# Causal row maxima: units of one full PSUM bank, a plain maximum, and the diagonal mask added in place

### Which function is being tuned?

```python
q, k, v = x @ w_q.T, x @ w_k.T, x @ w_v.T          # 16 heads of 16
scores = jnp.einsum('bhqd,bhkd->bhqk', qh, kh) * hd ** (-0.5)
scores = jnp.where(causal, scores, jnp.float32(-1000000000.0))
attn = jax.nn.softmax(scores, axis=-1)
out = jnp.einsum('bhqk,bhkd->bhqd', attn, vh)
```

### What was edited?

The 48 units of a group, each one head and 128, 256, 384 or 512 keys, become 36 units that all fill a bank with 512 columns. For each tile of 128 queries there is one unit with the diagonal 128x128 blocks of all four heads (8 in a group); the keys left of the diagonal are covered by units of one head and four key blocks (16), of two heads and two blocks each (8), and of four heads and one block each (4). Only the diagonal units get a mask: VectorE adds it in place in PSUM. Then, for every unit, a plain `tensor_reduce` along the free axis writes one maximum for each head into a slot; a further small `tensor_reduce` over four slots forms the row maxima, twice in a group. The number of first-pass matmuls of a group is 80 instead of 48, with the same 18,432 columns. The prices in `timeline` are changed too.

```diff
-UNITS = [(qt, h, k0, min(k0 + CW, (qt + 1) * P))
-         for qt in range(BT) for h in range(GH) for k0 in range(0, (qt + 1) * P, CW)]
+def score_units():
+    out = []
+    for qt in range(BT):
+        out.append((qt, 0, GH, qt, 1, 3))
+        four, two, one = qt // 4 * 4, qt % 4 // 2 * 2, qt % 2
+        out += [(qt, h, 1, 0, 4, 0) for h in range(GH) if four]
+        out += [(qt, h, 2, four, 2, 1) for h in range(0, GH, 2) if two]
+        out += [(qt, 0, GH, four + two, 1, 2)] * one
+    return out
...
-PE_COL, DVE_COL, DVE_STEP, ACT_COL, ACT_STEP, POOL_MASK, HOP = 0.42, 1.05, 70, 0.72, 180, 350, 60
+PE_COL, DVE_DIAG, DVE_UNIT, ACT_COL, ACT_STEP, POOL_MASK, HOP = 0.42, 690, 690, 0.84, 170, 350, 60
...
-        mask = sb("mask", [P, S], BF16)
+        mask = sb("mask", [P, GH, P], BF16)
...
-                s = ring_at[ring_bank(n)][:, 0:k1 - k0]
-                col = (qt // CT + k0 // CW) * MX + h * CT + qt % CT
+                s = ring_at[ring_bank(n)][:, :].rearrange("p (h k) -> p h k", h=nh)
+                col = qt // CT * MX + h * CT + qt % CT
                 dve.wait_ge(s_ready.sem, s_ready.after(G * NU + u))
-                apart(dve)
-                dve.tensor_tensor_reduce(out=s, in0=s, in1=mask[:, S - qt * P - P + k0:S - qt * P - P + k1], scale=1.0,
-                                         scalar=-3.0e38, op0=ALU.add, op1=ALU.max,
-                                         accum_out=rmx[:, g % 2, col:col + 1]).then_inc(ring_free.sem, 1)
-                if u == NU - 1:
+                if slot == 3:
+                    d = G * BT + qt
+                    dve.tensor_tensor(s, s, mask[:, :, :], ALU.add).then_inc(causal_max.sem, 1)
+                    dve.wait_ge(causal_max.sem, causal_max.after(d))
+                dve.tensor_reduce(part_mx[:, g % 2, col:col + (nh - 1) * CT + 1:CT, slot], s, AX.X,
+                                  ALU.max).then_inc(ring_free.sem, 1)
+                if u in (NU0 - 1, NU - 1):
+                    i = int(u == NU - 1)
                     dve.wait_ge(ring_free.sem, done)
-                    h1 = rmx[:, g % 2, MX:2 * MX]
-                    dve.tensor_tensor(h1, h1, rmx[:, g % 2, 2 * MX:3 * MX], ALU.max).then_inc(mx_both.sem, 1)
+                    if not first(G) and not first(G - 1):
+                        dve.wait_ge(mT_ready.sem, mT_ready.after(2 * (G - 2) + i))
+                    cols = slice(i * MX, (i + 1) * MX)
+                    dve.tensor_reduce(rmx[:, g % 2, cols], part_mx[:, g % 2, cols, :], AX.X,
+                                      ALU.max).then_inc(mx_done.sem, 1)
...
-                pe.matmul(s[:, 0:k1 - k0], Q[g][0:PARTS, qt // CT, h, qt % CT * P:(qt % CT + 1) * P],
-                          K[g][0:PARTS, h, k0:k1], start=True, stop=True).then_inc(s_ready.sem, 1)
+                for j in range(nh):
+                    last = pe.matmul(s[:, j * nk * P:(j + 1) * nk * P],
+                                     Q[g][0:PARTS, qt // CT, h0 + j, qt % CT * P:(qt % CT + 1) * P],
+                                     K[g][0:PARTS, h0 + j, kt * P:(kt + nk) * P], start=True, stop=True)
+                last.then_inc(s_ready.sem, 1)
```

More of the change, by code:

```diff
@@ L85 @@
 NDIAG = sum(q[3] for q in QUADS)
-UNITS = [(qt, h, k0, min(k0 + CW, (qt + 1) * P))
-         for qt in range(BT) for h in range(GH) for k0 in range(0, (qt + 1) * P, CW)]
+def score_units():
[7 more added lines that the diff above has]
+    return out
+UNITS = score_units()
 NU = len(UNITS)
-NU0 = CT * GH
+NU0 = sum(u[0] < CT for u in UNITS)
 MX = CT * GH
+SLOTS = 4
 def after_groups(b, g, k):
@@ L128, in timeline @@
     out, units, dealt, walked = [], 0, 0, 0
-    all1 = sum(UNITS[u][3] - UNITS[u][2] for _, u in walk1)
+    all1 = len(walk1) * CW
     t = dve = act = pool = o_free = 0
@@ L151, in timeline @@
             ahead, u = walk1[units]
-            w = UNITS[u][3] - UNITS[u][2]
-            t = max(t, ring[-RING]) + w * PE_COL
-            dve = max(dve, t + HOP) + w * DVE_COL + DVE_STEP
+            t = max(t, ring[-RING]) + CW * PE_COL
+            dve = max(dve, t + HOP) + DVE_UNIT + (DVE_DIAG if UNITS[u][5] == 3 else 0)
             ring.append(dve + HOP)
             out.append(("scores1", ahead, u))
-            units, dealt = units + 1, dealt + w
+            units, dealt = units + 1, dealt + CW
             if units == min(NU - NU0 + RING, len(walk1)):
@@ L339, in build @@
             slot(0)
-            rmx = sb("rmx", [P, 2, 3 * MX], F32, r)
+            part_mx = sb("part_mx", [P, 2, 2 * MX, SLOTS], F32, r)
+            rmx = sb("rmx", [P, 2, 2 * MX], F32, r)
             mx_rest = sb("mx_rest", [CT * GH, 2, P], F32, r)
@@ L412, in build @@
         s_ready, ring_free = Tally(sem("s_ready")), Tally(sem("ring_free"))
-        mx_both = Tally(sem("mx_both"))
+        slots_ok, mx_done = sem("slots_ok"), Tally(sem("mx_done"))
+        causal_max = Tally(sem("causal_max"))
         st_ready, p_done = Tally(sem("st_ready")), Tally(sem("p_done"), 2)
@@ L803, in _ @@
             pool.memset(ident[:, :], 0.0).then_inc(ident_ok, 1)
-            pool.memset(mask[:, :], 0.0).then_inc(ident_ok, 1)
+            pool.memset(mask[:, :, :], 0.0).then_inc(ident_ok, 1)
             pool.memset(mean_w[:, :], 1.0 / S).then_inc(consts, 1)
@@ L808, in _ @@
                                pattern=[[-1, P]], channel_multiplier=1).then_inc(consts, 1)
-            tri = mask[:, S - P:S]
-            pool.affine_select(out=tri, in_=tri, compare_op=ALU.is_ge, fill=MASKED, base=0,
-                               pattern=[[-1, P]], channel_multiplier=1).then_inc(consts, 1)
+            pool.affine_select(out=mask[:, :, :], in_=mask[:, :, :], compare_op=ALU.is_ge, fill=MASKED, base=0,
+                               pattern=[[0, GH], [-1, P]], channel_multiplier=1).then_inc(consts, 1)
             pool.wait_ge(consts, 4)
@@ L1226, in row_max @@
                 G = b * GROUPS + g
-                qt, h, k0, k1 = UNITS[u]
-                s = ring_at[ring_bank(n)][:, 0:k1 - k0]
-                col = (qt // CT + k0 // CW) * MX + h * CT + qt % CT
+                qt, h, nh, _, _, slot = UNITS[u]
+                s = ring_at[ring_bank(n)][:, :].rearrange("p (h k) -> p h k", h=nh)
+                col = qt // CT * MX + h * CT + qt % CT
                 dve.wait_ge(s_ready.sem, s_ready.after(G * NU + u))
-                if u == 0 and not first(G) and not first(G - 1):
-                    dve.wait_ge(mT_ready.sem, mT_ready.after(2 * G - 3))
-                apart(dve)
-                dve.tensor_tensor_reduce(out=s, in0=s, in1=mask[:, S - qt * P - P + k0:S - qt * P - P + k1], scale=1.0,
-                                         scalar=-3.0e38, op0=ALU.add, op1=ALU.max,
-                                         accum_out=rmx[:, g % 2, col:col + 1]).then_inc(ring_free.sem, 1)
-                if u == NU - 1:
-                    dve.wait_ge(ring_free.sem, done)
-                    h1 = rmx[:, g % 2, MX:2 * MX]
-                    dve.tensor_tensor(h1, h1, rmx[:, g % 2, 2 * MX:3 * MX], ALU.max).then_inc(mx_both.sem, 1)
+                if slot == 3:
[6 more added lines that the diff above has]
+                    i = int(u == NU - 1)
+                    dve.wait_ge(ring_free.sem, done)
+                    if not first(G) and not first(G - 1):
[3 more added lines that the diff above has]
+                                      ALU.max).then_inc(mx_done.sem, 1)
             def core_maxrows(b, g, i, n):
@@ L1296, in start @@
                         core_maxrows(0, *a, n)
+            dve.memset(part_mx[:, :, :, :], -3.0e38).then_inc(slots_ok, 1)
+            dve.wait_ge(slots_ok, 1)
             for t in range(BT):
@@ L1424, in scores1 @@
             def scores1(b, g, u, s):
-                qt, h, k0, k1 = UNITS[u]
+                qt, h0, nh, kt, nk, _ = UNITS[u]
                 if u == 0:
                     pe.wait_ge(stack_in[g].sem, stack_in[g].after(b))
-                pe.matmul(s[:, 0:k1 - k0], Q[g][0:PARTS, qt // CT, h, qt % CT * P:(qt % CT + 1) * P],
-                          K[g][0:PARTS, h, k0:k1], start=True, stop=True).then_inc(s_ready.sem, 1)
+                for j in range(nh):
[3 more added lines that the diff above has]
+                last.then_inc(s_ready.sem, 1)
             def scores2(b, g, i, pair):
@@ L1462, in core_maxrows @@
             def core_maxrows(b, g, i, s):
-                if i:
-                    pe.wait_ge(mx_both.sem, mx_both.after(b * GROUPS + g))
+                pe.wait_ge(mx_done.sem, mx_done.after(2 * (b * GROUPS + g) + i))
                 pe.transpose(s[0:MX, 0:P], rmx[:, g % 2, i * MX:(i + 1) * MX], ident[:, :]).then_inc(mT_ready.sem, 1)
```

### What does the profiler show before the change?

One profiled execution on the slowest core, in us unless ns is written; L12 is line 12 of the kernel. 1 busy time (PEld: TensorE's weight loads), 2 busy tenths in 40 slices (PEclk: granted clock), 3 DMA queues, 4 the chain that ended last, 5 costly groups with the idle time before them and its releaser, 6 DMA issues.

```text
span 1378.8 us, 26704 instructions
## 1 busy us (share of the span) xinstructions
PE 1278.7 (93%) x7656; PEld 848.6 (62%) x7656; DVE 839.8 (61%) x2511; ACT 570.8 (41%) x916; POOL 395.8 (29%) x559
## 2 busy tenths in 40 slices
PE   7999999987988998799999989999988999999998
PEld 5888888875766763233333333333333788888887
DVE  5433333445776769699979979998981333333332
ACT  4222332443343220456556656665656432222222
POOL 3333333323233224122222222222222332223233
PEclk9999999998999996799999999999999999999999
DMA  8000000004224726634343543555000111100100
GB/s 275 1 0 0 0 0 0 1 8 145 81 80 129 152 77 95 91 71 71 71 72 74 89 81 64 84 83 86 14 10 24 39 30 30 30 19 27 30 15 17
DMA packets 90208, 78.15 MB, mean 57 GB/s; under 512 B 27904, under 2 KB 79104, under 8 KB 89856
## 3 DMA queue, kind: packets, MB, share of 16 engines
q1 hardware_dynamic: 90112, 76.98, 26.0%
HBM read 47.19 MB, written 29.36 MB: 56 GB/s over the span
## 4 chain that ended last, share of the span: by engine, by line
PE 76%; DVE 11%; issue 8%; ACT 2%; DMA 1%; DVEq 1%; SPq 1%; POOL 0%; POOLq 0%; ACTq 0%
PE big L486 33%; PE bank L512 13%; PE bank L1458 8%; PE bank L1429 8%; PE big L1443 7%; PE bank L486 5%; DVE bank L1235 4%; DVE rmx L1235 2%; PE bank L467 2%; ACT PT L1032 1%; DVE X L1193 1%; DVE xn L457 1%; DMA Vg<-v_groups 1%; PE bank L1467 1%; PE bank L528 0%
## 5 line engine op out<-in xcount | busy, mean ns | idle before, releaser
L1235 DVE CUSTOM_DVE_ANT_0 bank<-bank,mask 128x512 f32<-128x512 f32 (+3 forms) x768 | 408.1, 586 | 58.2 <-PE bank L1429 53.1
L1032 ACT ACTIVATE PT<-big 128x1024 f32<-128x1024 f32 (+3 forms) x384 | 292.6, 811 | 260.1 <-PE big L1443 259.6
L646 POOL TENSOR_TENSOR gT_l<-gated,gT_h 128x512 fp32r<-128x512 f32 x128 | 167.3, 1307 | 361.8 <-ACT gT_h L561 361.2
L1429 PE MATMUL bank<-K,Q 96*128 96x512 bf16 (+3 forms) x768 | 230.8, 343 | 15.4 <-DVE Lg L1265 5.2
L602 DVE TENSOR_TENSOR gated<-silu,big 128x512 f32<-128x512 f32 x128 | 88.0, 687 | 227.3 <-PE big L486 214.0
L880 POOL TENSOR_SCALAR_AFFINE_SELECT PT<-PT 128x256 f32<-128x256 f32 x256 | 102.9, 405 | 362.2 <-ACT PT L1032 359.6
L1443 PE MATMUL big<-Q,K 99*128 99x512 bf16 (+3 forms) x768 | 188.4, 332 | 18.1 <-issue 14.1
L567 ACT ACTIVATE silu<-big 128x512 f32<-128x512 f32 x128 | 76.5, 598 | 288.0 <-PE big L486 288.0
L1429 PEld LDWEIGHTS bank<-K,Q 96*128 96x128 bf16 x768 | 69.2, 98 | 192.9 <-DVE rmx L1235 144.6
L1458 PE MATMUL bank<-PT,Vg 128*32 128x512 f32 (+3 forms) x1536 | 167.8, 507 | 1.6 <-ACT PT L1032 1.3
L512 PE MATMUL bank<-wd_h,gT_h 128*128 128x256 f32 x512 | 145.3, 284 | 0.4 <-POOL gT_l L646 0.4
(11 more groups left out here) (148 smaller groups left out, 1932.7 us busy)
## 6 DMA issues: line engine op xcount, KB each, us to landing
Q<-q_parts SPq DMA_DIRECT2D x192, 64.0 KB, 4.3
K<-k_parts SPq DMA_DIRECT2D x96, 128.0 KB, 4.6
v_groups<-va SPq DMA_DIRECT2D x32, 256.0 KB, 3.0
Vg<-v_groups SPq DMA_DIRECT2D x16, 512.0 KB, 6.3
X<-in_x SPq DMA_DIRECT2D x8, 512.0 KB, 9.4
o_groups<-Lg SPq DMA_DIRECT2D x16, 256.0 KB, 2.1
o_in<-o_groups SPq DMA_DIRECT2D x32, 128.0 KB, 2.5
out<-X SPq DMA_DIRECT2D x8, 512.0 KB, 2.9
```

Of the source, the lines that this page charges most:

```text
L646: pool.tensor_tensor(gT[1][:, j, :], gated[:, j % 2, :], gT[0][:, j, :].bitcast(F32), ALU.subtract).then_inc(f.lo_done.sem, 1)
L1032: act.activation(PT[:, h0:h0 + 2, 0:w], st[:, :, 0:w], ACT.Exp, scale=SCALE).then_inc(p_done.sem, 1)
L1235: dve.tensor_tensor_reduce(out=s, in0=s, in1=mask[:, S - qt * P - P + k0:S - qt * P - P + k1], scale=1.0, scalar=-3.0e38, op0=ALU.add, op1 ...
L1429: pe.matmul(s[:, 0:k1 - k0], Q[g][0:PARTS, qt // CT, h, qt % CT * P:(qt % CT + 1) * P], K[g][0:PARTS, h, k0:k1], start=True, stop=True).th ...
```

### How long did it take before?

| | |
|---|---|
| time, median of 3 | 1380.5 us (1379.51 to 1381.58) |
| span of the profiled execution | 1378.8 us |
| TensorE matmul busy | 1278.7 us (93%) |
| VectorE busy | 839.8 us (61%) |
| ScalarE busy | 570.8 us (41%) |
| masked maximum, 768 units | 408.1 us busy, and 108.8 us for its accumulator reads |
| first-pass matmuls, 768 | 230.8 us busy |

### What was predicted before the run?

VectorE's time per group was taken as what counts: 27.7 for 25.0 us plus 0.4 for reductions, about 3.1 us more, 50 us over 16 groups. Half hidden in idle time, about 25 us showing: 1405 us, range 1382 to 1436.

### Faster or slower?

Run time went up by 4.0%.

The changed kernel takes 1437.2 us (1435.3 to 1437.6, 4 runs) against 1381.0 us (1379.5 to 1384.0) for the kernel before in the same measurement: a ratio of 1.040, 95% interval 1.039 to 1.042. It is 56 us slower; I had forecast 25 us. The profiled executions span 1435.7 and 1378.8 us.

A forecast was written before the change was run, and what follows sets the result against it.

The forecast's parts named there:

- The direction: Whole kernel: the change makes it slower, chance 0.80, against 0.13 for faster and 0.07 for the same.
- VectorE's added work: Attention core: VectorE's units cost 27.7 us a group in place of 25.0; with small reductions about 3.1 us more.
- the small reductions: VectorE, in each group: the two reductions over the slots add some 0.4 us net.
- About half of it goes into idle time that is there now: Attention core: VectorE's present idle time takes about half of the added 50 us; about 25 us show at the end.
- full, even units would starve VectorE less: Attention core: full, even units leave VectorE waiting less than the short ones did; reason given for the half hidden.
- the 32 extra weight loads of a group would mostly hide: TensorE, in each group: its columns stay the same and the 32 added weight loads mostly don't show.
- a full clock: Attention core: TensorE's clock is full in the profiled stretch before the change; no change of it was priced.
- The way to the other side: Attention core: TensorE's order bounds; three-bank ring is better served by 36 even units, VectorE fits gaps; 1368 us; faster 0.13.

### Why was the prediction wrong?

The direction was right. The size was not: +25 us forecast, +56 us measured.

**The main cause is the order of the work on TensorE and VectorE that the change brought with it, not the changed instructions by themselves.** The change also raised VectorE's prices in the build-time model that fixes this order. The model then charges VectorE 36 x 0.69 + 8 x 0.69 = 30.4 us for a group's units, where the starts in the trace give 27.4; in the kernel before it charged 22.7 us against the 25.0 worked out from the trace. With VectorE believed to be that slow, first-pass units are dealt out late, and the last four of a turn (the steps from one group to the next) are left behind the output transpose, where TensorE has no second-pass work to do beside them. The changed kernel with VectorE's two prices set to the measured 0.60 and 0.72 us, and nothing else changed, took 1382.9 us against 1380.0 for the kernel before: 54 of the 56 us gone. With just those four units moved back behind the transpose it took 1441.2 us, though about 3 us a batch of that was a wait for ScalarE that the changed kernel doesn't have. The kernel before, with only VectorE's prices raised 1.22 times, took 1413.0 us. So the order alone costs 33 us with the old instructions and 54 us with the new ones. What it costs depends on how much VectorE has to do: with the mask additions left out, the kernels in the order of the change and in the one with corrected prices lie 27 us apart (1383.4 and 1355.9 us).

**VectorE's added work: mechanism right, size somewhat high.** I had put 27.7 us for the maxima and additions of a group in place of 25.0; the starts give 27.4, which is 38 us over 16 groups. With the small reductions I had 50 us. VectorE's busy time rose by 8.4 us a batch, 34 us in four.

**"About half of it goes into idle time that is there now": the step that failed.** I took the idle time as a reserve that the added work would fill, and wrote that full, even units would starve VectorE less. VectorE's idle time rose instead, from 15.6 to 21.0 us a batch. With the corrected prices it fell to 8.5 us (121.0 busy of 129.4), and the batch took the time of before: the reserve was there, and within a batch it took all of the added work, not half, but only in an order that puts units beside TensorE's other work. The new prices stood in the diff; I treated the order as given and put the change of it at nothing, without a reason.

**TensorE: only its columns and weight loads were weighed, not its clock.** That the 32 extra weight loads of a group would mostly hide was right: with the corrected prices they are all there, and a batch takes 129.4 us. But I had noted a full clock and kept it. The change made TensorE wait at the end of a group's turn (busy 3.75 of 6 us), and behind these waits its granted clock fell to 0.50, the 1.2 GHz level, where in the kernel before this happened only at the turn of the batch loop. The mean fell from 0.97 to 0.90. With the matmuls of six tail units issued three times over, which keeps TensorE busier and leaves VectorE and the order alone, the clock was 0.98 and the time 1413.5 us: about 24 of the 56 us. This is not an exact price of the clock: the extra matmuls take time themselves, and 0.98 is a little above the 0.97 of before. The Trainium skill's page "TensorE: Matmul & The Clock Gate", section "Terms", puts the penalty of a throttled stretch at its length times the missing part of the clock. By that, as an estimate, 0.10 of a batch's 143.6 us after less 0.03 of 129.7 before is 10.5 us a batch, about 42 us in four; the run gave back 24. The measurement decides; no run shows how much of the difference is the extra matmuls' own time and how much is slowed matmuls that nothing waited for.

**The fill: not in the sum.** Ahead of the first batch there is no second pass to hide anything, and the first matmul of the second pass came 10.8 us later. Without the mask additions it came 5.8 us later, so the additions are about 5 us of it. With the corrected prices it still came 8.7 us later; that kernel was 9.9 us behind at the second turn of the batch loop, and 4.6 us at the end of the profiled executions.

**The way to the other side** (TensorE's order is the real bound, and even units serve it better) named the right thing with the wrong sign. The order was the bound, and the change made it worse. Even units didn't help by themselves: with the corrected prices the changed kernel is 0.17% slower.

**What the mask addition costs** depends on the order too. Left out, it saved 54 us in the changed kernel (1383.4 us) and 27 us in the one with corrected prices (1355.9 us), of 92 us of VectorE's time. With the addition apart and the prices corrected, the kernel took 1382.9 us; the kernel before, with its fused mask and maximum and the accumulator reads, took 1380.0 us. So taking them apart won nothing.

What stays open: which steps of the order carry, one by one, the 33 us that were left at a full clock, and what the other half of the 10.8 us in the fill is.

### What carries over to other kernels?

When a kernel's order of work comes from a cost model, its prices are part of the change: check them against the distances between starts in the trace, not the busy times (0.69 busy, 0.60 apart here), because 11% too much on one engine cost 54 us here, and the new instructions with corrected prices 3 us. The error need not weigh the same on both sides: the model of the kernel before charges VectorE 9% too little (22.7 for 25.0 us) and has no such tail. Idle time in a profile is a reserve only for work that can be placed there; ask what each engine has to do in the last steps of a stage. Here a short stretch in which TensorE, waiting for another engine, was busy 3.75 of 6 us was paid again afterwards in its clock.

### What did the runs show of the hardware?

More matmuls made the kernel faster: with 8,680 in place of 8,168, the 512 added ones only repeating results, it took 1413.5 in place of 1437.2 us, as the granted clock stayed up. A maximum that waits for the mask addition just ahead of it on VectorE started 0.72 us behind it, where independent maxima started 0.60 us apart, with both operations busy 0.69 us: the wait on its own engine's result cost 0.12 us. The fused mask and maximum with its accumulator read took 0.65 us from start to start, 0.05 us more than the plain maximum.
